# Line and neighbour projections made once in the opening and kept as tables, instead of in every token tile

## Chip, cores and metric

The kernel runs on one core of one Trainium2 chip. The metric is the device time of one execution in microseconds (us); for several runs it is their median. Engines: PE (TensorE, with its weight loads as PEld), DVE (VectorE), ACT (ScalarE), POOL (GpSimd), SP (SyncE, which here only issues transfers). "PEclk" is the granted clock of PE as a share of the full one: 1.00 is 2.4 GHz, 0.50 is 1.2 GHz.

## The reference

```python
xn = layernorm(x)                              # x: 8192 x 256, fp32
keep = first 64 positives of each row of adj   # adj: 8192 x 8192, int32
cnt = keep.sum(axis=1)
nb_mean = keep @ xn / maximum(cnt, 1)
xj = leaky_relu(nb_mean @ W_nb.T + b_nb)
xi = leaky_relu(xn @ W_line.T + b_line)
x = x + xi + where(cnt > 0, xj, 0)
xf = layernorm(x)
probs = softmax(xf @ gate_w.T + adaptive_bias) # 64 experts, top 8, capacity 512
x = x + moe(xf, probs) + shared_expert(xf)     # both silu(xf@w1)*(xf@w3)@w2, 256 -> 512 -> 256
```

This is the sense of it, shortened. A row of `adj` has about two positives on average.

## The kernel before

The work has three phases, one after the other.

**Opening.** x comes in 8 chunks of 8 sub-tiles of 128 rows. DVE makes the layer-norm statistics and a Newton root, ACT normalises each sub-tile (L567), and SP stores every chunk to the table `xn_d` in DRAM (L375). PE does nothing here. The transfer of the first 4 MB tile of `adj` is issued after chunk 3, that of the second only when all of `xn_d` is stored (L393), since both phases use the same buffers.

**Token tiles.** 64 tiles of 128 rows go through a software pipeline; in pipeline step i an engine does a different stage of tiles i+1, i, i-1, i-2, i-3 and i-4. Tiles 8 to 59 run in a hardware loop with four steps in its body, the others are written out. Each engine runs its own list in order, with semaphores between them:

- ACT: sign of the next tile (L582, 8192 columns, with a sum along the row), exp of tile i-3 (L594), its tanh, copies of PE's results (`sums_t` L607, `z_sb` L613, `h_t` L619, `ranks_sb` L624), three DMA issues (L626 ranks, L630 rows, L635 base of the output), zeros for `near` (L575), copy `xf_t` (L644).
- DVE: find (L815), which looks for the first eight positives of a row (8200 columns), then neg_max, the leaky line and neighbour terms (`lz_sb`, L893), their sum with x (L897, L904), the second layer norm, routing, and the gated hidden values of the shared expert (`u_sb` L981, `g_sb` L987). Rows with more than eight positives are found again in a branch (three tiles here).
- POOL: eight indirect gathers of 128 rows from `xn_d` into `near` (L479).
- PE: transposes of the tile's own rows (L1148), 32 matmul instructions in fp32 that sum the eight gathered rows, times 1/cnt in `mean_diag`, into a transposed mean (L1153), bias and the two projections (L1162, L1165), ranks (L1174, L1176), transposes of `g_sb` (L1182), the shared expert's output y (L1188), transposes of the normalised row (L1198), gate (L1204, L1206) and hidden layer h (L1216).
- SP: the next tile of `adj`, and 128 rows each of x and `xn_d` (L404, L405).

**Experts.** From about 1464 us on each expert gathers its rows and runs its products in split fp32r (L1248 to L1250). The change does not touch this phase.

Of the kernel before, what the change touches and what calls it, by code (L numbers as in the profile page):

```python
# [65 lines left out]
def graph_moe_kernel(nc, x, adj, w_nb_t, b_nb, w_line_t, b_line, gate_t, gate_b,  # L66
# [36 lines left out]
    xn_d = nc.dram_tensor("xn_d", (T, D), fp32, kind="Internal").ap()  # L103
# [4 lines left out]
    with ctx:  # L108
# [11 lines left out]
        ones_row = sb("ones_row", [1, P])  # L120
        zeros = sb("zeros", [P, CQ * ROW])
# [4 lines left out]
        w_line_sb = sb("w_line_sb", [P, DC, D])  # L126
        w_nb_sb = sb("w_nb_sb", [P, DC, D])
        gate_sb = sb("gate_sb", [P, DC, E])
        gate_b_sb = sb("gate_b_sb", [1, E])
        bias_sb = sb("bias_sb", [1, 2 * D])  # L130
# [19 lines left out]
        def tsb(name, shape, dt=fp32):  # L150
# [14 lines left out]
        x_sb = tsb("x_sb", [P, 4, D])  # L165
        xn_sb = tsb("xn_sb", [P, 4, D])
        sums_t = tsb("sums_t", [P, 2 * DC, P])
        cnt1 = tsb("cnt1", [P, 1])
        inv_cnt = tsb("inv_cnt", [P, 1])
        any_nb = tsb("any_nb", [P, 4, 1])  # L170
        mean_diag = tsb("mean_diag", [P, P])
        z_sb = tsb("z_sb", [P, 2 * D])
        lz_sb = tsb("lz_sb", [P, 2 * D])
# [32 lines left out]
        LN_OUT = 4  # L206
        ln_out = [adj_sb[:, 1, s * NQ * D:(s + 1) * NQ * D].bitcast(fp32)
                  .rearrange("p (q d) -> p q d", q=NQ) for s in range(LN_OUT)]
# [24 lines left out]
        ps_sums = bank[0][:, :].rearrange("p (c t) -> p c t", c=2 * DC)  # L233
        ps_z = bank[1]
# [21 lines left out]
        ln_written = sem("ln_written")  # L256
        ln_stored = [sem(f"ln_stored{s}") for s in range(LN_OUT)]
        adj_in = [sem(f"adj_in{s}") for s in range(2)]
        x_in = [sem(f"x_in{s}") for s in range(4)]
        xn_in = [sem(f"xn_in{s}") for s in range(4)]  # L260
# [13 lines left out]
        sums_copied = sem("sums_copied")  # L274
        proj_done = sem("proj_done")
        z_copied = sem("z_copied")
        z_read = sem("z_read")
# [3 lines left out]
        x1_link = sem("x1_link")  # L281
        xf_done = sem("xf_done")
# [59 lines left out]
        N_W = 11  # L342
# [3 lines left out]
        xn_ln = xn_d.rearrange("(p q) d -> p q d", p=P)  # L346
# [7 lines left out]
        def _(sp):  # L354
            def ln_load(c):

                if c >= LN_IN:
                    sp.wait_ge(ln_written, c - LN_IN + 1)
                sp.dma_start(ln_in[c % LN_IN], x_ln[:, c * NQ:(c + 1) * NQ, :]).then_inc(ln_x_in[c % LN_IN], 16)
# [3 lines left out]

            sp.wait_ge(c_pool, N_POOLC)
# [7 lines left out]
            for c in range(CHUNKS):  # L372

                sp.wait_ge(ln_written, c + 1)
                sp.dma_start(xn_ln[:, c * NQ:(c + 1) * NQ, :], ln_out[c % LN_OUT]).then_inc(ln_stored[c % LN_OUT], 16)  # L375
                if c + LN_IN < CHUNKS:
                    ln_load(c + LN_IN)
                if c == 3:
                    adj_load(Tile(0, 0))
            for dst, src in ((w_line_sb, w_line_t), (w_nb_sb, w_nb_t), (gate_sb, gate_t),  # L380
                             (ws1_sb, ws1), (ws3_sb, ws3), (ws2_sb, ws2)):
                sp.dma_start(dst[:, :, :], src.rearrange("(k p) n -> p k n", p=P)).then_inc(weights_in, 16)
            sp.dma_start(gate_b_sb[:, :], gate_b.rearrange("(a n) -> a n", a=1)).then_inc(weights_in, 16)
            for part, src in enumerate((b_line, b_nb)):
                sp.dma_start(bias_sb[:, part * D:(part + 1) * D], src.rearrange("(a n) -> a n", a=1))\
                  .then_inc(weights_in, 16)

            sp.dma_start(rows_d[T:T + C, :].rearrange("(p q) n -> p (q n)", p=P), zeros[:, :])\
# [3 lines left out]
            for s in range(LN_OUT):  # L392
                sp.wait_ge(ln_stored[s], 16 * (CHUNKS // LN_OUT))  # L393
            adj_load(Tile(0, 1))

            def step(i, valid):
                if not valid(0):
                    return
                if i.at_least(2):
                    adj_load(i)  # L400
                if i.at_least(4):
                    sp.wait_ge(xf_done, i.n - 3)
                    sp.wait_ge(sums_done, i.n - 3)
                sp.dma_start(x_sb[:, i.slot(4), :], x[bass.ds(i.n * P, P), :]).then_inc(x_in[i.slot(4)], 16)  # L404
                sp.dma_start(xn_sb[:, i.slot(4), :], xn_d[bass.ds(i.n * P, P), :]).then_inc(xn_in[i.slot(4)], 16)  # L405
# [44 lines left out]
        def _(pool):  # L450
# [20 lines left out]

            rounds = pool.alloc_register("pool_more_rounds")
            pool.reg_mov(rounds, 0)
            for s in range(LN_OUT):
                pool.wait_ge(ln_stored[s], 16 * (CHUNKS // LN_OUT))

            def gather(out_ap, idx_ap, signal):

                pool.indirect_dma_start(out=out_ap, out_offset=None, in_=xn_d,  # L479
# [80 lines left out]
        def _(act):  # L560

            for c in range(CHUNKS):
                act.wait_ge(ln_scaled, c + 1)
                if c >= LN_OUT:
                    act.wait_ge(ln_stored[c % LN_OUT], 16 * (c // LN_OUT))
                for q in range(NQ):
                    last = act.activation(ln_out[c % LN_OUT][:, q, :], ln_in[c % LN_IN][:, q, :], ACT.Identity,  # L567
                                          scale=ln_rstd[:, c % 2, q:q + 1], bias=ln_shift[:, c % 2, q:q + 1])
                last.then_inc(ln_written, 1)
# [772 lines left out]
```

## Time and profile before

| | |
|---|---|
| median of 3 runs | 2635.52 us (2634.78 to 2636.53) |
| the profiled execution | 2638.02 us, its span 2636.3 us |
| opening, to the first find | 61.12 us |
| first to fourth find | 63.95 us |
| fourth find to last find (60 steps) | 1252.11 us |
| last find to first expert product | 86.90 us |
| experts | 1172.22 us |

The stretches are cut at the starts of DVE's find instructions (L815), which mark the pace of the token tiles. The profiled execution took 2638.02 us, 2.5 us more than the median of the runs, and 1.7 us of it lie outside the span.

### The profile page before, as it was taken

The numbers are of one execution on the slowest core, as the hardware profiler recorded it, in microseconds if no ns is written. First come the engines' busy times: TensorE is split into PE (matmuls) and PEld (weight loads), VectorE is DVE, ScalarE is ACT, GpSimd is POOL, SyncE is SP. The second block draws the span as 40 slices with busy tenths as digits, with TensorE's granted clock in tenths as the row PEclk, the third lists the DMA queues.
The fourth block names the chain that finished last, engine by engine and source line by source line (L and its number), as shares of the span: only waits on it lengthen the run. The fifth ranks groups of instructions, "written<-read, shape, count | busy, mean of one in ns | idle before, by whom it ended". The sixth has DMA issues, their size and how long they took to land.

```text
span 2636.3 us, 41749 instructions
## 1 busy us (share of the span) xinstructions
PE 2181.7 (83%) x11969; PEld 1718.4 (65%) x11969; DVE 1946.8 (74%) x4442; ACT 1457.5 (55%) x1859; POOL 1320.5 (50%) x1065
## 2 busy tenths in 40 slices
PE   0388848788478847888887799999999999999997
PEld 0255525555355525555554688888888888888886
DVE  6588878888888878888984566766766766766763
ACT  6466636665366536656661455555555555555553
POOL 0343334434344434344441366766766766766664
PEclk9899979999799979999998899999999999999998
DMA  8866736676467646767741566666666666666663
GB/s 350 336 267 252 281 121 266 250 281 236 151 253 280 235 152 253 269 245 260 276 172 38 170 161 156 149 163 153 149 164 154 148 164 154 147 164 154 149 162 39
DMA packets 209534, 522.21 MB, mean 198 GB/s; under 512 B 50851, under 2 KB 152674, under 8 KB 199127
## 3 DMA queue, kind: packets, MB, share of 16 engines
q1 hardware_dynamic: 110854, 408.14, 41.3%
q0 software_dynamic: 74880, 92.55, 18.8%
q10 hardware_dynamic: 23632, 19.95, 2.3%
q14 instruction: 144, 1.17, 0.1%
q8 instruction: 24, 0.39, 0.1%
HBM read 510.74 MB, written 63.06 MB: 218 GB/s over the span
## 4 chain that ended last, share of the span: by engine, by line
PE 67%; issue 13%; DVE 6%; DMA 4%; ACT 4%; ACTq 3%; POOL 1%; DVEq 1%; POOLq 0%; SPq 0%
PE bank L1248 14%; PE bank L1250 14%; PE bank L1249 14%; PE bank L1216 7%; PE bank L1153 6%; PE bank L1165 3%; PE bank L1283 2%; DMA near<-xn_d,idx 2%; DVE idx L815 2%; PE bank L1162 2%; PE bank L1204 1%; PE bank L1182 1%; ACT sums_t L607 1%; DVE idx_more L837 1%; ACTq L626 1%
## 5 line engine op out<-in xcount | busy, mean ns | idle before, releaser
L479 POOL DMA_INDIRECT near<-xn_d,idx x512 | 513.2, 1002 | 797.9 <-DVE idx L815 590.6
L815 DVE FIND_INDEX8 idx<-ones,sign_sb 128x8 uint32<-128x8200 bf16 x64 | 556.4, 8693 | 0.0
L530 POOL DMA_INDIRECT gathered<-rows_d,slot_ids x256 | 333.4, 1303 | 350.2 <-issue 265.6
L550 POOL DMA_INDIRECT out<-y_sb,add_ids x256 | 446.6, 1744 | 105.4 <-issue 85.9
L582 ACT ACTIVATE sign_sb<-adj_sb,minus_half 128x8192 bf16<-128x8192 int32 x64 | 455.2, 7112 | 22.6 <-DMA adj_sb<-in_adj 22.6
L1248 PE MATMUL bank<-slots_high,w_high 128*128 128x512 f32 x1024 | 407.0, 397 | 1.9 <-DVE w_low L1065 1.9
L1250 PE MATMUL bank<-slots_high,w_low 128*128 128x512 f32 x1024 | 401.1, 392 | 0.0
L1249 PE MATMUL bank<-slots_low,w_high 128*128 128x512 f32 x1024 | 400.5, 391 | 0.0
L663 ACT ACTIVATE silu<-bank 128x512 f32<-128x512 f32 x256 | 151.8, 593 | 442.7 <-PE bank L1250 442.7
L1071 DVE TENSOR_TENSOR eh_sb<-silu,bank 128x512 f32<-128x512 f32 x256 | 175.3, 685 | 258.7 <-ACT silu L663 258.7
L1216 PE MATMUL bank<-ws_sb,xf_t 128*128 128x512 f32 x512 | 305.0, 752 | 0.0
L1065 DVE TENSOR_TENSOR w_low<-w_sb,w_high 128x1024 fp32r<-128x1024 f32 x192 | 234.4, 1222 | 90.2 <-ACT w_high L683 89.5
L1248 PE MATMUL bank<-w_high,eh_high 128*128 128x256 f32 x1024 | 295.8, 289 | 2.8 <-issue 2.8
L1249 PE MATMUL bank<-w_low,eh_high 128*128 128x256 f32 x1024 | 290.5, 284 | 0.0
L1250 PE MATMUL bank<-w_high,eh_low 128*128 128x256 f32 x1024 | 290.2, 283 | 0.0
L1153 PE MATMUL bank<-mean_diag,near 128*128 128x128 f32 x2048 | 248.6, 280 | 13.6 <-DMA near<-xn_d,idx 13.3
L1153 PEld LDWEIGHTS bank<-mean_diag,near 128*128 128x128 f32 x2048 | 240.9, 196 | 16.0 <-DMA near<-xn_d,idx 16.0
L1250 PEld LDWEIGHTS bank<-slots_high,w_low 128*128 128x128 f32 x1024 | 193.3, 189 | 41.6
L1248 PEld LDWEIGHTS bank<-slots_high,w_high 128*128 128x128 f32 x1024 | 193.6, 189 | 40.2 <-DVE w_low L1065 2.1
L1249 PEld LDWEIGHTS bank<-slots_low,w_high 128*128 128x128 f32 x1024 | 193.9, 189 | 38.2
L1216 PEld LDWEIGHTS bank<-ws_sb,xf_t 128*128 128x128 f32 x512 | 116.7, 238 | 136.7 <-issue 135.4
L1248 PEld LDWEIGHTS bank<-w_high,eh_high 128*128 128x128 f32 x1024 | 197.1, 192 | 3.3 <-issue 3.2
(141 smaller groups left out, 3651.2 us busy)
## 6 DMA issues: line engine op xcount, KB each, us to landing
adj_sb<-in_adj SPq DMA_DIRECT2D x64, 4096.0 KB
w_sb<-in_w SPq DMA_DIRECT2D x192, 512.0 KB, 4.6
rows_d<-row ACTq DMA_DIRECT2D x64, 160.0 KB, 2.4
sign_sb<-in_x SPq DMA_DIRECT2D x8, 1024.0 KB, 8.0
xn_d<-adj_sb SPq DMA_DIRECT2D x8, 1024.0 KB, 7.9
x_sb<-in_x SPq DMA_DIRECT2D x64, 128.0 KB, 2.2
xn_sb<-xn_d SPq DMA_DIRECT2D x64, 128.0 KB, 2.5
near<-xn_d,idx POOLq DMA_INDIRECT x512, 3.1
```

The source lines that it names most:

```text
L479: pool.indirect_dma_start(out=out_ap, out_offset=None, in_=xn_d, in_offset=bass.IndirectOffsetOnAxis(idx_ap, 0), bounds_check=T - 1, oob_i ...
L530: pool.indirect_dma_start(out=gathered[s][:, q, :], out_offset=None, in_=rows_d, in_offset=bass.IndirectOffsetOnAxis(slot_ids[t.slot(4)][: ...
L550: pool.indirect_dma_start(out=out, out_offset=bass.IndirectOffsetOnAxis(add_ids[t.slot(4)][:, q:q + 1], 0), in_=y_sb[t.slot(2)][:, q, :], ...
L582: act.activation(sign_sb[:, i.slot(2), 0:T], adj_sb[:, i.slot(2), :], ACT.Sign, bias=minus_half[:, :], scale=1.0, accum_out=sign_sum[:, i. ...
L815: dve.max_index(idx[s][:, :], ones8[:, :], sign_sb[:, s, :]).then_inc(idx_ready, 1)
L1065: return dve.tensor_tensor(low, value, high.bitcast(fp32), ALU.subtract)
L1071: dve.tensor_tensor(eh_sb[j % 2][:, :], silu_sb[j % 2][:, :], pe_h3[j % 2][:, :], ALU.mult)\
L1153: last = pe.matmul(ps_sums[:, DC + h, :], lhsT=near[:, s, k, h * P:(h + 1) * P], rhs=mean_diag[:, :], start=(k == 0), stop=(k == NBR - 1))
L1216: last = pe.matmul(ps[:, :], lhsT=xf_t[:, h, :], rhs=w[:, h, :], start=(h == 0), stop=(h == DC - 1))
L1248: pe.matmul(ps, lhsT=lh, rhs=rh, start=start, stop=False)
L1249: pe.matmul(ps, lhsT=lh, rhs=rl, start=False, stop=False)
L1250: return pe.matmul(ps, lhsT=ll, rhs=rh, start=False, stop=stop)
```

## The change

In the opening PE now projects each normalised sub-tile with both weight matrices: two transposes into PSUM, a high part rounded to fp32r by ACT and the remainder by DVE, then two bias products and six products of 512 columns (high times high, high times low, low times high, for two halves of the 256 inputs). The neighbour half is stored without its nonlinearity as table `nb_d`. The line half becomes x + leaky_relu(.), built by ACT (`rise`), DVE (`begin_line`) and POOL (an addition), and is stored as table `line_d`. The token tiles gather from `nb_d`; PE sums the eight gathered rows by products with the identity, ACT scales the sum by 1/cnt on its way out of PSUM, DVE makes the leaky part and adds the row of `line_d`. Transposes, projections, `mean_diag` and `any_nb` (the factor 0 for rows without neighbours) go. The three stores of a step are issued by SP instead of ACT.

```diff
@@ SP
+            for part, (w, b) in enumerate(((w_nb_t, b_nb), (w_line_t, b_line))):
...
+                sp.wait_ge(nb_copied, NQ * (c + 1))
+                sp.dma_start(nb_ln[:, c * NQ:(c + 1) * NQ, :], nb_out[c % LN_OUT]).then_inc(ln_stored[c % LN_OUT], 16)
...
+                sp.wait_ge(line_done, NQ * (c + 1))
+                sp.dma_start(line_ln[:, c * NQ:(c + 1) * NQ, :], line_out[c % LN_OUT]).then_inc(ln_stored[c % LN_OUT], 16)
...
             def step(i, valid):
...
+                if valid(-2):
+                    adj_load(i.back(-2))
+                if valid(-1):
+                    line_load(i.back(-1))
+                if valid(3):
+                    t = i.back(3)
+                    sp.wait_ge(ranks_copied, t.n + 1)
+                    sp.dma_start(ranks_d[:, bass.ds(t.n, 1), :].rearrange("e a p -> e (a p)"),
+                                 ranks_sb[:, t.slot(4), :]).then_inc(ranks_out[t.slot(4)], 16)
+                    sp.wait_ge(route_link, ROUTE * (t.n + 1))
+                    sp.dma_start(rows_d[bass.ds(t.n * P, P), :], row[t.slot(4)][:, :])\
+                      .then_inc(row_out[t.slot(4)], 16)
+                if valid(4):
+                    t = i.back(4)
+                    sp.wait_ge(base_done, t.n + 1)
+                    sp.dma_start(out[bass.ds(t.n * P, P), :], base[:, t.slot(2), :])\
+                      .then_inc(base_out[t.slot(2)], 16)
@@ ACT, opening
+            for n in range(NT + 2):
+                if n < NT:
+                    act.wait_ge(xt_done, n + 1)
...
+                    act.activation(xt_high[n % 2][:, :], ps_xt[n % 2], ACT.Copy).then_inc(xt_rounded, 1)
...
+                    act.activation(rise[m % 3][:, :], ps_proj[m % 3][:, D:2 * D], ACT.Relu, scale=0.99)\
+                       .then_inc(risen, 1)
...
+                    act.activation(nb_out[c % LN_OUT][:, q, :], ps_proj[m % 3][:, 0:D], ACT.Copy)\
+                       .then_inc(nb_copied, 1)
@@ ACT, token tiles
-                    act.activation(sums_t[:, :, :], ps_sums, ACT.Copy).then_inc(sums_copied, 1)
...
-                    act.activation(z_sb[:, :], ps_z[:, :], ACT.Copy).then_inc(z_copied, 1)
+                    act.activation(mean_sb[:, :], ps_sums, ACT.Copy, scale=inv_cnt[:, t.slot(2), :])\
+                       .then_inc(mean_done, 1)
@@ DVE, opening
+            def low_of_xt(n):
+                dve.wait_ge(xt_rounded, n + 1)
+                dve.tensor_tensor(xt_low[n % 2][:, :], ps_xt[n % 2], xt_high[n % 2][:, :].bitcast(fp32), ALU.subtract)\
+                   .then_inc(xt_split, 1)
...
+                dve.scalar_tensor_tensor(out=line_out[c % LN_OUT][:, q, :], in0=ps_proj[n % 3][:, D:2 * D], scalar=0.01,
+                                         in1=ln_in[c % LN_IN][:, q, :], op0=ALU.mult, op1=ALU.add)\
+                   .then_inc(line_begun, 1)
@@ DVE, token tiles
-                dve.tensor_scalar(mean_diag[:, :], ident[:, :], inv_cnt[:, :], None, ALU.mult)\
-                   .then_inc(nbr_ready, 1)
+                dve.nop().then_inc(nbr_ready, 1)
...
-                    dve.scalar_tensor_tensor(out=lz_sb[:, :], in0=ps_z[:, :], scalar=0.01, in1=z_sb[:, :],
-                                             op0=ALU.mult, op1=ALU.max).then_inc(z_read, 1)
...
+                    dve.scalar_tensor_tensor(out=nb_sb[:, :], in0=mean_sb[:, :], scalar=0.01, in1=mean_sb[:, :],
+                                             op0=ALU.mult, op1=ALU.max).then_inc(nb_done, 1)
...
+                    dve.tensor_tensor(x1[:, s4, :], line_sb[:, s4, :], nb_sb[:, :], ALU.add).then_inc(x1_done, 1)
@@ PE, opening
+                    pe.matmul(ps[:, :], lhsT=ones_row_r[:, :], rhs=bias_high[:, :], start=True, stop=False)
+                    pe.matmul(ps[:, :], lhsT=ones_row_r[:, :], rhs=bias_low[:, :], start=False, stop=False)
+                    pe.wait_ge(xt_split, m + 1)
+                    for h in range(DC):
...
+                        pe.matmul(ps[:, :], lhsT=high, rhs=w_high[:, h, :], start=False, stop=False)
+                        pe.matmul(ps[:, :], lhsT=high, rhs=w_low[:, h, :], start=False, stop=False)
+                        last = pe.matmul(ps[:, :], lhsT=low, rhs=w_high[:, h, :], start=False, stop=(h == DC - 1))
@@ PE, token tiles
+                    for k in range(NBR):
+                        pe.wait_ge(near_in[s][k], 16 * (t.round(2) + 1))
+                        last = pe.matmul(ps_sums, lhsT=ident[:, :], rhs=near[:, s, k, :],
+                                         start=(k == 0), stop=(k == NBR - 1))
```

The opening on PE is new. In the list of the changed kernel one sub-tile from the middle of it stands as follows (`near` is where the normalised sub-tile lies, `xt_high` and `xt_low` its transposed parts).

```order
L1218 MATMUL bank<-ident,near 128x128 [waits xt_split,ln_normed]
L1218 MATMUL bank<-ident,near 128x128
L1226 MATMUL bank<-bias_high,ones_row_r 128x512 [waits line_begun]
L1227 MATMUL bank<-bias_low,ones_row_r 128x512
L1232 MATMUL bank<-w_high,xt_high 128x512 [waits xt_split]
L1233 MATMUL bank<-w_low,xt_high 128x512
L1234 MATMUL bank<-w_high,xt_low 128x512
```

Behind these rows the last three come once more, for the second half of the inputs; then the next sub-tile's transposes. The transposes belong to the sub-tile after the one whose products follow.

On PE in a step of the token tiles, before, between the sums of the gathered rows and the transposes of `g_sb`:

```order
L1153 MATMUL bank<-mean_diag,near 128x128 [waits near_in0_7]
L1153 MATMUL bank<-mean_diag,near 128x128 x8
L1162 MATMUL bank<-bias_sb,ones_row 128x512 [waits z_read,sums_copied]
L1165 MATMUL bank<-w_line_sb,sums_t 128x256 x2
L1165 MATMUL bank<-w_nb_sb,sums_t 128x256 x2
L1174 MATMUL bank<-before,mask 64x128 [waits ranks_copied,mask_done]
L1176 MATMUL bank<-ones_bf,mask_sum 64x128 [waits mask_summed]
L1182 MATMUL bank<-ident,g_sb 128x128 [waits xft_copied,g_done]
```

And in the changed kernel at the same place:

```order
L1261 MATMUL bank<-near,ident 128x256 [waits near_in0_6]
L1261 MATMUL bank<-near,ident 128x256 [waits near_in0_7]
L1270 MATMUL bank<-before,mask 64x128 [waits mask_done]
L1272 MATMUL bank<-ones_bf,mask_sum 64x128 [waits mask_summed]
L1278 MATMUL bank<-ident,g_sb 128x128 [waits xft_copied,g_done]
```

The projections, and with them the wait for ACT's copy of the sums, no longer stand ahead of the transposes of `g_sb`.

On SP one step of the changed kernel, where before only the `adj` load and two loads of 128 rows stood:

```order
L389 DMA adj_sb<-in_adj 128x8192 [waits sign_done]
L419 DMA line_sb<-line_d 128x256 [waits x1_done]
L431 DMA ranks_d<-ranks_sb 64x128 [waits ranks_copied]
L434 DMA rows_d<-row 128x320 [waits route_link]
L439 DMA out<-base 128x256 [waits base_done]
```

The load of `adj` for tile i+2 in step i now stands behind the three stores of step i-1 and their waits.

## Rows read from the trace of the kernel before

**Rows 1.** Page: the span; a group of DVE (busy, mean ns, idle before).

```profile
span 2636.3 us, 41749 instructions
...
L1065 DVE TENSOR_TENSOR w_low<-w_sb,w_high 128x1024 fp32r<-128x1024 f32 x192 | 234.4, 1222 | 90.2 <-ACT w_high L683 89.5
```

**Rows 2.** Stretch of the tile steps: time, busy by engine, PEclk, DMA share.

```profile
125.07:1377.18 1252.11, 951.61 (x4502) 642.55 (x4501) 1052.16 (x2623) 722.46 (x661) 504.27 (x504) 0.91 0.63 238
```

**Rows 3.** Waits of DVE, 125.07 to 1377.18: line, cause, us, times, longest.

```profile
...
DVE inv_sum L901 <- ACT e_sb L594: 49.2, 33, 2.7
DVE count L806 <- issue: 33.1, 12, 3.1
...
```

**Rows 4.** DVE, one step: start us, us, engine, line, op, tiles, idle before.

```profile
505.02 8.69 DVE L815 FIND_INDEX8 idx<-ones,sign_sb 128x8 uint32<-128x8200 bf16 x1
...
513.94 0.15 DVE L883 TENSOR_SCALAR neg_max<-mx 128x1 f32<-128x1 f32 x1
...
515.11 0.15 DVE L901 RECIPROCAL inv_sum<-e_sum 128x1 f32<-128x1 f32 x1
...
515.62 0.25 DVE L909 TENSOR_SCALAR probs<-e_sb,inv_sum 128x64 f32<-128x64 f32 x1
...
518.60 0.68 DVE L987 SCALAR_TENSOR_TENSOR g_sb<-u_sb,bank 128x512 f32<-128x512 f32 x1
...
520.76 0.29 DVE L871 TENSOR_SCALAR mean_diag<-ident,inv_cnt 128x128 f32<-128x128 f32 x1 [1.01 <-issue]
520.96 0.15 DVE L746 SCALAR_TENSOR_TENSOR root_sb<-root_sb 128x1 f32<-128x1 f32 x1
...
522.57 0.14 DVE L811 TENSOR_SCALAR any_nb<-count 128x1 f32<-128x1 f32 x1
...
522.70 8.69 DVE L815 FIND_INDEX8 idx<-ones,sign_sb 128x8 uint32<-128x8200 bf16 x1
```

**Rows 5.** DVE near the end of the tile steps.

```profile
...
1429.14 0.16 DVE L901 RECIPROCAL inv_sum<-e_sum 128x1 f32<-128x1 f32 x1 [0.47 <-ACT e_sb L594]
...
```

**Rows 6.** ACT in that step.

```profile
...
505.02 1.91 ACT L575 ACTIVATE near<-zeros 128x2048 f32<-128x2048 f32 x1 [1.86 <-issue]
506.83 0.37 ACT L644 ACTIVATE xf_t<-bank 128x256 f32<-128x256 f32 x1
...
514.20 0.30 ACT L594 ACTIVATE e_sb<-bank,neg_max 128x64 f32<-128x64 f32 x1
...
```

**Rows 7.** PE ahead of it.

```profile
501.72 0.66 PE L1182 MATMUL bank<-ident,g_sb 128*128 128x128 f32 x4 [0.46 <-DVE g_sb L987]
...
504.89 0.38 PE L1198 MATMUL bank<-ident,row 128*128 128x128 f32 x2
```

**Rows 8.** Waits of PE, 125 to 1377.

```profile
...
PE bank L1182 <- DVE g_sb L987: 6.7, 12, 0.7
...
```

**Rows 9.** Two stretches of L1188: time, PE busy, PEld busy, PEclk, DMA.

```profile
503.06:505.05 1.99, 1.99 (x8) 1.44 (x8) 1.00 0.12 28
1421.73:1425.51 3.78, 3.78 (x8) 2.52 (x8) 0.50 0.25 82
```

**Rows 10.** PE in an expert stretch: time, busy, PEclk, DMA.

```profile
1605.20:1608.39 3.19, 3.19 (x15) 1.00 0.64 131
```

**Rows 11.** The first normalisation of the opening.

```profile
...
13.39 1.58 ACT L567 ACTIVATE adj_sb<-sign_sb,ln_shift,ln_rstd 128x256 f32<-128x256 f32 x3 [11.22 <-DVE ln_shift L781]
...
```

**Rows 12.** ACT, second and third sign.

```profile
82.28 7.12 ACT L582 ACTIVATE sign_sb<-adj_sb,minus_half 128x8192 bf16<-128x8192 int32 x1 [19.79 <-DMA adj_sb<-in_adj]
...
94.15 7.12 ACT L582 ACTIVATE sign_sb<-adj_sb,minus_half 128x8192 bf16<-128x8192 int32 x1 [2.85 <-DMA adj_sb<-in_adj]
```

**Rows 13.** Waits of DVE, 0 to 125.07.

```profile
...
DVE mean_diag L871 <- PE bank L1153: 8.9, 1, 8.9
...
```

**Rows 14.** DVE and PE behind the last tile.

```profile
1403.16 0.69 DVE L987 SCALAR_TENSOR_TENSOR g_sb<-u_sb,bank 128x512 f32<-128x512 f32 x1
...
1409.46 0.66 PE L1182 MATMUL bank<-ident,g_sb 128*128 128x128 f32 x4
```

More of the change, by code:

```diff
@@ L255, in graph_moe_kernel @@
         ln_scaled = sem("ln_scaled")
[L256 removed]
+        ln_normed = sem("ln_normed")
+        xt_done = sem("xt_done")
+        xt_rounded = sem("xt_rounded")
+        xt_split = sem("xt_split")
+        projected = sem("projected")
+        nb_copied = sem("nb_copied")
+        risen = sem("risen")
+        line_begun = sem("line_begun")
+        line_done = sem("line_done")
+        wp_in = sem("wp_in")
+        wp_rounded = sem("wp_rounded")
+        wp_split = sem("wp_split")
         ln_stored = [sem(f"ln_stored{s}") for s in range(LN_OUT)]
         adj_in = [sem(f"adj_in{s}") for s in range(2)]
[L259 to L260 removed]
+        line_in = [sem(f"line_in{s}") for s in range(4)]
         sign_done = sem("sign_done")
@@ L470, in _ @@
             pool.memset(minus_half[:, :], -0.5).then_inc(c_pool, 1)
+            for n in range(NT):
+                c, q = n // NQ, n % NQ
+                pool.wait_ge(line_begun, n + 1)
+                pool.wait_ge(risen, n + 1)
+                pool.tensor_tensor(line_out[c % LN_OUT][:, q, :], line_out[c % LN_OUT][:, q, :], rise[n % 3][:, :],
+                                   ALU.add).then_inc(line_done, 1)
             rounds = pool.alloc_register("pool_more_rounds")
@@ L560, in _, with ln_norm @@
         def _(act):
[L562 to L569, printed above, removed]
+            def ln_norm(n):
+                c, q = n // NQ, n % NQ
+                if q == 0:
+                    act.wait_ge(ln_scaled, c + 1)
+                if n >= 2:
+                    act.wait_ge(xt_done, n - 1)
+                act.activation(xn_ring[n % 2], ln_in[c % LN_IN][:, q, :], ACT.Identity,
+                               scale=ln_rstd[:, c % 2, q:q + 1], bias=ln_shift[:, c % 2, q:q + 1])\
+                   .then_inc(ln_normed, 1)
@@ L810, in find @@
                 link.did(dve.tensor_scalar(cnt1[:, :], count[:, :], 1.0, float(CAP), ALU.max, ALU.min))
-                link.did(dve.tensor_scalar(any_nb[:, i.slot(4), :], count[:, :], 1.0, None, ALU.min))
                 if i.at_least(2):
@@ L902, in graph_layer_and_route @@
                 if tg:
-                    g.wait()
-                    g.did(dve.scalar_tensor_tensor(out=x1[:, s4, :], in0=lz_sb[:, D:2 * D],
-                                                   scalar=any_nb[:, s4, :], in1=x1[:, s4, :],
-                                                   op0=ALU.mult, op1=ALU.add))
+                    dve.wait_ge(nb_done, tg.n + 1)
+                    dve.wait_ge(line_in[s4], 16 * (tg.round(4) + 1))
+                    dve.tensor_tensor(x1[:, s4, :], line_sb[:, s4, :], nb_sb[:, :], ALU.add).then_inc(x1_done, 1)
                 if tr:
```

254 lines of the change are left out of this document (140 added, 114 removed).

## The prediction

> **What bounds the kernel now.** I read the page first, for the phases, then the stretches cut at DVE's finds, then DVE's waits, then one step in the order of time on DVE, ACT and PE. The expert phase is not edited. In the 60 steps from the fourth find to the last one, 1252.11 us, DVE is busy for 1052 us and PE for 952 us at a mean granted clock of 0.91 [rows 2]. Without a disturbance the period from find to find is 522.70 − 505.02 = 17.68 us, and DVE has no gap in it but about 1 us of issue ahead of `mean_diag` [rows 4]. So DVE sets the pace, and two things lengthen a step: DVE waits 49.2 us in all, in 33 steps, for ACT's exp, and at 12 loop edges it loses 33.1 us to issue [rows 3].
>
> Why is exp late? It stands behind sign on ACT, sign behind `xf_t`, that behind PE's transposes of the row (L1198), y and the transposes of `g_sb` (L1182). In only 12 of the 60 steps did L1182 wait for `g_sb` itself [rows 8]; in the others DVE was ready and PE's list was not, since the sums, ACT's copy of them and the projections stand ahead of L1182. A second brake is on ACT: `xf_t` starts at 506.83, the moment `near`'s zeroing ends, although its transposes began at 504.89; the zeroing itself was held back 1.86 us by the issue of the three stores [rows 6, 7].
>
> **What the change costs: the opening.** Per sub-tile PE gets eight products of 512 columns in fp32r and two transposes. In the expert phase products of this shape start every 0.228 us at full clock: 14 begin in 3.19 us, and the fifteenth of the row had begun ahead [rows 10]. Two transposes take at most 0.38 us, less when the next work overlaps their end [rows 7]; I take 0.23. That is 8 × 0.228 + 0.23 = 2.05 us, and 64 of them 131 us. The other engines have less to do per sub-tile than this: ACT four passes over 256 columns, at 0.37 us for `xf_t` of that size and about 0.53 for a normalisation (three in 1.58 us) [rows 6, 11], about 1.65; DVE three passes over 256, one root step and its share of the aggregates, below 1.6 by the same sizes. POOL's addition of 256 columns has no near row; I take it as hidden, and it would set the pace only above 2.05 us.
>
> The first normalisation starts at 13.39 now [rows 11]. Ahead of the first product now come the rounding of the weights by ACT and its remainder by DVE; the remainder of a tile of that size takes 1.22 us [rows 1], and the rounding I take as long. With statistics of two chunks made first, I put the first product at 18 us (15 if the loads hide these, 22 if they don't). The products then end at about 150, ACT's first sign may start at 151.5, and the first find comes at 159, since a sign takes 7.12 us [rows 12] and a few short instructions follow.
>
> From there the ramp is shorter than before. The second `adj` tile may be loaded when both tables are stored, about 158.7; tiles of `adj` land 94.15 − 82.28 = 11.87 us apart [rows 12], so the third sign starts at 158.7 + 2 × 11.87 = 182.4. From that sign to the fourth find there were 125.07 − 94.15 = 30.92 us, of which 8.9 us were DVE waiting for PE's sums ahead of `mean_diag` [rows 2, 12, 13]. That wait has gone with `mean_diag`: 22.0 us stay. The fourth find then comes at 204.4, **79 us later** than before. I keep 75 (earlier landings) to 85 (the first load as slow as the 19.79 us wait shown [rows 12]).
>
> **What it gives: DVE.** From neg_max to probs there are 515.62 − 513.94 = 1.68 us [rows 4]. The leaky part is now 256 wide and one addition goes. inv_sum can't come before exp has ended; where it waited for that alone, it started 0.15 + 0.47 = 0.62 us after neg_max [rows 5]. What lies behind, inv_sum and one operation of 256 columns, takes 515.62 − 515.11 = 0.51 us as before [rows 4]. So 1.68 − 0.62 − 0.51 = 0.55 us are saved. `mean_diag` becomes an empty instruction: 520.96 − 520.76 = 0.20 us; the read of the flags ahead of it (1.01 us issue) stays. `any_nb` goes, at most 0.13 us to the find with another load between; I take 0.06 [rows 4]. Together 0.81 us, a period of 16.87 us, and **−49 us** over 60 steps (bounds 0.55 and 0.95 per step: −33 and −57).
>
> **The waits for exp.** L1182 no longer stands behind the projections, and `xf_t` no longer behind stores and zeroing. From L1182 to exp there were 514.20 − 501.72 = 12.48 us [rows 6, 7]. `xf_t` could start after its transposes, 0.38 us and a hand-over of 0.05, so 1.5 us earlier: 10.98. From neg_max to the end of `g_sb` there are 519.28 − 513.94 = 5.34 us [rows 4], less 0.55. The loop through PE and ACT is thus 4.79 + 0.05 + 10.98 = 15.8 us, while exp is wanted 0.26 us after a neg_max that comes every 16.87: 1.3 us of slack, where before there was none. The 49.2 us go: **−49 us**. New ones can come, **+15 us** by my choice: PE loses the projections, is done with the sums earlier (h starts 1.5 us sooner) and then has some 4 us with nothing but two rank products before `g_sb` is ready. y is what follows. Its eight records take 1.99 us at a granted clock of 1.00 and 3.78 us at 0.50, where PE had little work just ahead, behind the last tile [rows 9]. If y lies at half, 1.79 − 1.3 = 0.5 us a step are lost; in the 48 steps without a loop edge (there DVE's own 2.7 us cover it [rows 3]) that is 24 us. If the transposes of `g_sb` and of the row are slow too, 0.9 × (0.66 + 0.38) more [rows 7], 1.4 us a step or 69 us. Nothing is the lower end. I take y slow in about six steps of ten.
>
> The Trainium skill ("TensorE: Matmul & The Clock Gate", "HAM oscillation — how this bites in real kernels") says that gaps between groups of products bring back the half rate each time. By that rule the two clocks of [rows 9] would be met in every step, and the sum would take the 24 us or more.
>
> **SP and the tail.** ACT's three issues cost SP nothing that is waited for, with one exception: the load of `adj` for tile i+2 now stands behind the stores of the step before, whose last waits end with ACT's ranks. In the step shown these come behind `g_sb` (end 519.28) and two short copies, about 520.5 [rows 4]; the sign that needs the tile starts two periods after the one at about 507.1 (behind `xf_t` [rows 6]), at 507.1 + 33.7 = 540.8. That is 20 us, and a tile lands in 12 [rows 12]. Hidden; each microsecond beyond it would cost 60 us. Behind the last find `g_sb` ends at 1403.16 + 0.69, but L1182 starts at 1409.46, behind the projections [rows 14]: 5.6 us, **−6 us**.
>
> **Sum** against the profiled execution of 2638.02 us: +79 − 49 − 49 + 15 − 6 = −10, so 2628. It ran 2.5 us above the median of the runs, 2635.5: **2625.5 us** there. A measurement of this kernel can tell about 0.2%, 5.3 us, from no change.
>
> **Rivals.**
> - *The half clock in every step* (slower). Speaks for it: the gap on PE ahead of `g_sb` is new, and the mean clock in the steps is 0.91 already [rows 2]. Against it: in the step shown y runs at full clock [rows 9], though PE had waited for `g_sb` and `h_t` ahead of it. It decides from W = 79 − 49 − 49 − 6 = −25, so 25 us of new waits, 0.5 us a step, which is y alone at half in all 48 steps. With half of what the transposes add, about 0.95 us a step, 46 us: +21, 2656.
> - *The opening isn't paced by 2.05 us* (slower). A hand-over between PE, ACT and DVE that doesn't overlap, or POOL's addition, gives 2.5 us: 64 × 0.45 = +29, net +19, 2654. Against it: the transposes of one sub-tile stand ahead of the products of the one before, and no engine's sum comes near 2.
> - *No new waits at all*: −25, 2610. For it: 1.3 us slack. Against it: the gap before y.
> - *The change doesn't do what it says, SP holds `adj` back*: with loads 1 us too late on average +50, about 2685. Against it: 8 us of margin.
>
> **How the numbers follow.** The forecast with W from 5 to 24 us: 0.40 (2615 to 2634, of which 0.10 are within 0.2% of no change). No new waits: 0.12. Half clock everywhere: 0.23 (0.05 within). Slow opening: 0.17 (0.03 within). SP: 0.05. Others 0.03, on the slow side. Faster: 0.30 + 0.12 = 0.42; within 0.2%: 0.18; slower: 0.40. The range is 2604 (no waits, 5 us of the bounds of DVE's term and the opening) to 2664 (either slow rival with 10 us from the upper bounds); the forecast's own is 2615 to 2634.
>
> **What would show it.** The last product of the opening at about 150 and a pitch of 2.05 us per sub-tile; the first find at 159, the fourth at 204; undisturbed periods of 16.9 us; DVE's waits for exp near 15 us in all; L1278, the transposes of `g_sb`, starting at the end of `g_sb` in nearly all steps; granted clock of y; no wait of sign for `adj` after the ramp; the first expert product some 6 us nearer to the last find. A pitch above 2.4 us in the opening, or exp waits above 40 us, would make the forecast wrong.

## The result, and the profile after

The changed kernel takes 2670.07 us, median of 4 runs (2666.92 to 2675.72), against 2636.03 us for the kernel before: a ratio of 1.0125, 95% interval 1.0099 to 1.0152. It is slower by 1.3%, where 0.4% faster was forecast; the time lies above the range. The execution profiled took 2669.48 us.

The page's first line, and the stretches cut at the first, the fourth and the last find (L904) and at the end of the first expert products; the columns are those of [rows 2]:

```profile
span 2667.4 us, 39455 instructions
0.00:184.43 184.43, 160.81 (x640) 105.41 (x640) 92.23 (x373) 102.52 (x263) 50.43 (x81) 0.98 0.47 175
184.43:236.07 51.64, 16.96 (x37) 9.72 (x37) 31.24 (x41) 27.18 (x11) 22.16 (x22) 0.53 1.01 409
236.07:1410.10 1174.03, 824.22 (x2820) 534.75 (x2819) 999.31 (x2443) 682.62 (x602) 507.76 (x506) 0.82 0.64 245
1410.10:1495.20 85.10, 52.84 (x189) 32.73 (x187) 41.59 (x145) 14.70 (x34) 17.66 (x18) 0.72 0.25 78
```

The 60 steps between the fourth and the last find take 1174.03 us where they took 1252.11 [rows 2]: 78 us are gained, almost as forecast (83). All of it, and more, is spent ahead: the fourth find comes at 236.07 instead of 125.07, 111 us later, where 79 were forecast. PE's granted clock is 0.98 up to the first find, so the opening isn't slow for a low clock. One sub-tile of it on PE (start us, us, instruction):

```profile
102.29 0.38 PE L1218 MATMUL bank<-ident,near 128*128 128x128 f32 x2
102.60 0.49 PE L1226 MATMUL bank<-bias_high,ones_row_r 1*128 1x512 f32 x1
102.94 0.39 PE L1227 MATMUL bank<-bias_low,ones_row_r 1*128 1x512 f32 x1
103.26 0.51 PE L1232 MATMUL bank<-w_high,xt_high 128*128 128x512 f32 x1
103.60 0.40 PE L1233 MATMUL bank<-w_low,xt_high 128*128 128x512 f32 x1
103.83 0.40 PE L1234 MATMUL bank<-w_high,xt_low 128*128 128x512 f32 x1
104.07 0.39 PE L1232 MATMUL bank<-w_high,xt_high 128*128 128x512 f32 x1
104.30 0.40 PE L1233 MATMUL bank<-w_low,xt_high 128*128 128x512 f32 x1
104.53 0.40 PE L1234 MATMUL bank<-w_high,xt_low 128*128 128x512 f32 x1
104.77 0.38 PE L1218 MATMUL bank<-ident,near 128*128 128x128 f32 x2
```

From one pair of transposes to the next are 104.77 − 102.29 = 2.48 us; I had forecast 2.05. Four of the eight products start 0.31 to 0.34 us after the start of what stands ahead: the two bias products (L1226, L1227) and the two products behind them. The others start 0.23 to 0.24 apart, as in [rows 10]. The bias products have a left operand of one row (1\*128), all others one of 128. The waits of the weight loads in the opening (line, cause, us in total, times, longest) show the two places at which the height changes:

```profile
PEld bank L1232 <- issue: 23.0, 63, 0.4
...
PEld bank L1226 <- issue: 11.2, 64, 0.4
```

Here the weights of the first product after a change of height aren't loaded beside the product that runs, once 0.36 us and once 0.17 us per sub-tile.

Behind the opening, the third find waits 3.0 us for the sums of the first tile, and the fourth 2.3 us for those of the second. The gathers of the first tile were issued by 204.6:

```profile
203.56 1.00 POOL L521 DMA_INDIRECT near<-nb_d,idx  x1 [0.30 <-issue]
```

The last of them were taken by PE at 217.76, while `adj` was loading (DMA share 1.01 in this stretch, above). The two rows of DVE behind it are the waits of the finds:

```profile
217.76 1.22 PE L1261 MATMUL bank<-near,ident 128*128 128x256 f32 x2 [3.04 <-DMA near<-nb_d,idx]
```

```profile
219.09 0.09 DVE L904 MATCH_VALUE_LOAD idx<-ones,sign_sb 128x8 bf16 x1 [3.02 <-PE bank L1261]
...
235.99 0.09 DVE L904 MATCH_VALUE_LOAD idx<-ones,sign_sb 128x8 bf16 x1 [2.27 <-PE bank L1261]
```

In the steps, DVE's waits as in [rows 3], and the one of PE that answers to [rows 8]:

```profile
DVE root_sb L801 <- issue: 43.1, 40, 1.5
DVE count L896 <- issue: 32.3, 12, 2.9
...
DVE inv_sum L986 <- ACT e_sb L665: 29.4, 57, 2.0
```

```profile
PE bank L1278 <- DVE g_sb L1071: 65.6, 46, 1.9
```

PE's transposes of `g_sb` now wait for `g_sb` itself in 46 of 60 steps (12 before). And y mostly runs at the half clock: of its 60 groups of eight products in the steps, 50 took over 3.2 us, where before all 60 took under 2.3. One of them, and two short stretches, in the pause ahead of it and behind the pause (time, PE busy, PEclk, DMA share, GB/s); the sums of this step end at 655.70:

```profile
659.03 0.24 PE L1270 MATMUL bank<-before,mask 128*64 128x128 bf16 x1 [3.33 <-DVE mask L1018]
...
662.96 3.78 PE L1284 MATMUL bank<-ws_sb,h_t 128*128 128x256 f32 x8 [0.69 <-ACT h_t L686]
```

```profile
657.30:659.00 1.70, 0.00 (x0) 1.00 0.29 95
660.70:662.40 1.70, 1.12 (x4) 0.50 0.14 38
```

PE has nothing to do from 655.7 to 659.0; the clock is 1.00 in that pause and 0.50 behind it, while `g_sb` is transposed and y made. DVE's waits for exp go with it. Behind the 49 half-clock groups that can be set beside the exp of their own step, inv_sum waits 0.56 us on average, and behind the 7 at the full clock 0.12.

### The profile page after: what moved, and what is told of

Its sections match the earlier page's. It is cut to its first block, busy times and chain, and to the rows that moved or that the text cites. A ratio compares the mean times of both kernels' runs of the same rounds, so it can differ in the third digit from the quotient of the medians.

```text
span 2667.4 us, 39455 instructions
## 1 busy us (share of the span) xinstructions
PE 2207.6 (83%) x10817; PEld 1705.6 (64%) x10817; DVE 1945.9 (73%) x4380; ACT 1475.6 (55%) x1990; POOL 1310.9 (49%) x1129
## 4 chain that ended last, share of the span: by engine, by line
PE 60%; issue 15%; DVE 11%; ACT 6%; DMA 5%; POOL 2%; DVEq 1%; POOLq 0%; ACTq 0%; SPq 0%
PE bank L1344 14%; PE bank L1346 13%; PE bank L1345 13%; PE bank L1284 6%; ACT sign_sb L653 4%; DMA near<-nb_d,idx 4%; DVE idx L904 3%; PE bank L1379 2%; PE bank L1232 2%; PE bank L1278 1%; PE bank L1234 1%; PE bank L1233 1%; ACT h_t L686 1%; PE bank L1226 1%; POOL near L521 1%
## 5 line engine op out<-in xcount | busy, mean ns | idle before, releaser
L521 POOL DMA_INDIRECT near<-nb_d,idx x512 | 515.8, 1007 | 654.0 <-DVE idx L904 497.8
L904 DVE FIND_INDEX8 idx<-ones,sign_sb 128x8 uint32<-128x8200 bf16 x64 | 556.4, 8694 | 0.0
L572 POOL DMA_INDIRECT gathered<-rows_d,slot_ids x256 | 288.0, 1125 | 405.9 <-DVE slot_ids L1136 296.3
L592 POOL DMA_INDIRECT out<-y_sb,add_ids x256 | 432.5, 1690 | 107.3 <-issue 86.0
L1261 PE MATMUL bank<-near,ident 128*128 128x256 f32 x1024 | 255.4, 395 | 84.4 <-DMA near<-nb_d,idx 83.6
L1261 PEld LDWEIGHTS bank<-near,ident 128*128 128x128 f32 x1024 | 193.8, 194 | 161.7 <-DMA near<-nb_d,idx 107.9
L1312 PE MATMUL bank<-ws_sb,xf_t 128*128 128x512 f32 x512 | 268.8, 673 | 0.0
L1284 PE MATMUL bank<-ws_sb,h_t 128*128 128x256 f32 x512 | 213.7, 590 | 43.9 <-ACT h_t L686 43.9
L1284 PEld LDWEIGHTS bank<-ws_sb,h_t 128*128 128x128 f32 x512 | 148.5, 304 | 93.1 <-ACT h_t L686 62.4
```

Of the source, the lines that this page charges most:

```text
L521: pool.indirect_dma_start(out=out_ap, out_offset=None, in_=nb_d, in_offset=bass.IndirectOffsetOnAxis(idx_ap, 0), bounds_check=T - 1, oob_i ...
L572: pool.indirect_dma_start(out=gathered[s][:, q, :], out_offset=None, in_=rows_d, in_offset=bass.IndirectOffsetOnAxis(slot_ids[t.slot(4)][: ...
L592: pool.indirect_dma_start(out=out, out_offset=bass.IndirectOffsetOnAxis(add_ids[t.slot(4)][:, q:q + 1], 0), in_=y_sb[t.slot(2)][:, q, :], ...
L904: dve.max_index(idx[s][:, :], ones8[:, :], sign_sb[:, s, :]).then_inc(idx_ready, 1)
L1261: last = pe.matmul(ps_sums, lhsT=ident[:, :], rhs=near[:, s, k, :], start=(k == 0), stop=(k == NBR - 1))
L1284: last = pe.matmul(ps_y, lhsT=h_t[:, h, :], rhs=ws2_sb[:, h, :], start=(h == 0), stop=(h == IC - 1))
```

## The experiments

**1. Full height for the bias products.** The two products of one row become products of 128 rows with zeros.

```diff
-        bias_in = tsb("bias_in", [1, 2 * D])
+        bias_in = tsb("bias_in", [P, 2 * D])
...
-                    pe.matmul(ps[:, :], lhsT=ones_row_r[:, :], rhs=bias_high[:, :], start=True, stop=False)
-                    pe.matmul(ps[:, :], lhsT=ones_row_r[:, :], rhs=bias_low[:, :], start=False, stop=False)
+                    pe.matmul(ps[:, :], lhsT=ones_full_r[:, :], rhs=bias_high[:, :], start=True, stop=False)
+                    pe.matmul(ps[:, :], lhsT=ones_full_r[:, :], rhs=bias_low[:, :], start=False, stop=False)
```

> The changed kernel; only its two bias products of the opening use all 128 rows of PE (a left operand of ones, 128 by 128, and bias tiles that are zero but for row 0) instead of one row. The changed kernel's opening runs at 2.45 us per sub-tile at full clock, 0.40 more than forecast. Theory A: a product of another tile shape than the one ahead costs about 0.1 us more; with one shape for all eight products the pitch falls to about 2.1 us, the first find comes at about 163 instead of 184, and the kernel takes about 22 us less than the changed one, near 2648. Theory B: the extra time is hand-over between engines (PE's waits on semaphores ahead of the bias and the first split product): the pitch stays at 2.4 to 2.5 and the time within 5 us of 2670.

Measured: one execution of 2643.68 us, 26 less than the changed kernel's median. PE in its opening:

```profile
78.80 0.38 PE L1225 MATMUL bank<-ident,near 128*128 128x128 f32 x2
78.94 0.48 PE L1233 MATMUL bank<-bias_high,ones_full_r 128*128 128x512 f32 x1
79.25 0.39 PE L1234 MATMUL bank<-bias_low,ones_full_r 128*128 128x512 f32 x1
79.48 0.40 PE L1239 MATMUL bank<-w_high,xt_high 128*128 128x512 f32 x1
...
80.87 0.38 PE L1225 MATMUL bank<-ident,near 128*128 128x128 f32 x2
```

A sub-tile now takes 80.87 − 78.80 = 2.07 us, and the first find comes at 161.34 instead of 184.43. The work has grown (128 rows instead of one) and the time fell. Theory A holds, and theory B doesn't: the semaphores on which PE waits ahead of these products are all still in its list, and the two waits of the weight loads shown above are gone. Here too the second bias product starts 0.31 us after the first. Of the four late starts above, the change of height thus makes 0.17 and 0.03 us at the two bias products, and 0.09 and 0.10 at the two behind them.

**2. No bias products.** The kernel leaves the biases of both projections out.

```diff
-                    pe.matmul(ps[:, :], lhsT=ones_row_r[:, :], rhs=bias_high[:, :], start=True, stop=False)
-                    pe.matmul(ps[:, :], lhsT=ones_row_r[:, :], rhs=bias_low[:, :], start=False, stop=False)
...
-                        pe.matmul(ps[:, :], lhsT=high, rhs=w_high[:, h, :], start=False, stop=False)
+                        pe.matmul(ps[:, :], lhsT=high, rhs=w_high[:, h, :], start=(h == 0), stop=False)
```

> The changed kernel without the two bias products of the opening (the biases are left out of the result; row contents change a little, shapes don't). Theory A (shape changes cost): two products and two changes go, the pitch falls from 2.45 to about 1.7, first find at about 137, time near 2622. Theory B (hand-overs): only two products of 0.23 go, pitch about 2.0, first find about 156, time near 2640. If something other than PE then sets the pace, it shows as PE waiting.

Measured: 2612.47 us in one execution; the first find at 131.70, and between the transposes at 78.69 and 80.30 there are 1.61 us. Theory A again. Even at this pitch no other engine sets the pace: behind the first sub-tile PE waits for none in the opening.

**3. One bias product.** Experiment 1 with both parts in one tile.

```diff
+            dve.tensor_tensor(bias_high[32:33, :], bias_in[32:33, :], bias_high[32:33, :].bitcast(fp32), ALU.subtract)
...
-                    pe.matmul(ps[:, :], lhsT=ones_full_r[:, :], rhs=bias_low[:, :], start=False, stop=False)
```

> The changed kernel with one bias product of full height per sub-tile instead of two of one row: high part in row 0, remainder in row 32 of one tile, ones on the left. Theory A: seven products of one shape, 7 x 0.228 + 0.3 = 1.9 us a sub-tile, first find at about 150, time about 34 us below the changed kernel, near 2636, that is no difference to the kernel before. Theory B: pitch 2.2, first find at 169, time near 2654, slower than before by 0.7%.

Measured: 2626.10 us, median of 10 runs; ratio to before 0.9958 (0.9942 to 0.9973). The first find is at 146.31. The pitch:

```profile
79.46 0.38 PE L1225 MATMUL bank<-ident,near 128*128 128x128 f32 x2
79.59 0.47 PE L1233 MATMUL bank<-bias_high,ones_full_r 128*128 128x512 f32 x1
79.91 0.39 PE L1238 MATMUL bank<-w_high,xt_high 128*128 128x512 f32 x1
...
81.29 0.38 PE L1225 MATMUL bank<-ident,near 128*128 128x128 f32 x2
```

That is 1.83 us, less than theory A's 1.9, and the kernel is 0.4% faster than before, where theory A saw no difference. It is the gain that was forecast for the change, but by another sum: the forecast counted eight products a sub-tile, and this kernel has seven. With eight of one height (experiment 1) it isn't reached.

**4. The stores alone.** The kernel before, with the three stores issued by SP in the order of the changed kernel, and taken from ACT's step.

```diff
+                if valid(-2):
+                    adj_load(i.back(-2))
+                if valid(-1):
+                    row_load(i.back(-1))
+                if valid(3):
+                    t = i.back(3)
+                    sp.wait_ge(ranks_copied, t.n + 1)
...
-                    act.dma_start(ranks_d[:, bass.ds(t.n, 1), :].rearrange("e a p -> e (a p)"),
```

> The kernel before with one part of the change alone: ranks, rows and base are stored by SP in the order of the changed kernel, ACT issues no transfers in a step; projections stay in the tiles. Theory C: the late exp of before comes from ACT being held up between h_t and xf_t by the three issues and the zeroing behind them; with xf_t 1.5 us earlier, h and the sums end earlier, the projections are done when g_sb is, DVE's waits for exp fall from 49 to below 15 us and the opening stays as it was: about 2597, 1.5% faster than before. Rival D: the projections ahead of the transposes of g_sb make exp late; then the waits stay above 30 us and the gain is below 15 us.

Measured: 2636.75 us, ratio 0.9992 (0.9965 to 1.0019): no change that can be told. The waits of DVE and of PE from its fourth to its last find:

```profile
DVE inv_sum L906 <- ACT e_sb L611: 36.5, 12, 4.7
```

```profile
PE bank L1158 <- DMA near<-xn_d,idx: 65.4, 32, 3.3
...
PE bank L1187 <- DVE g_sb L992: 6.6, 11, 0.7
```

L1187 is what was L1182. It still waits for `g_sb` in 11 of 60 steps only. Now the sums wait for the gathers (65.4 us in 32 steps, where before it was 7.2 in 4), and the projections stand behind the sums as before. Rival D's numbers hold and theory C's time falls. Part of theory C is seen all the same: exp is late in 12 steps instead of 33, but there by up to 4.7 us instead of 2.7. In one of the 12 the sums wait 3.2 us for a gather, the projections follow them, and the transposes of `g_sb` start behind both. So taking ACT's issues away gains no time while the projections stay where they are.

**5. The order on PE.** The kernel before, with SP's stores and the projections behind the transposes of the row.

```diff
                     last.then_inc(xft_done, 1)
+                if valid(1):
+
+                    t = i.back(1)
+                    pe.wait_ge(sums_copied, t.n + 1)
...
+                    last.then_inc(proj_done, 1)
```

> The kernel before, no tables and no work moved to the opening: SP issues the three stores as in the changed kernel, and PE makes the bias and the two projections of a step behind the transposes of the row instead of ahead of the transposes of g_sb; ACT copies z_sb behind sign. All work is the same as before. Theory G: of the 78 us that the changed kernel gains in the tile steps, the part that is not DVE's shorter list (60 x 0.81 = 49 us at most) comes from the projections and the stores leaving the chain from the sums to sign, and can be had without the tables. Then the waits for exp fall from 49 to below 15 us and the time is about 2600, 1.3% below before, the opening unchanged (first find at 61). Rival H: the chain is held by the gathers that land late, and by the z copy that now delays exp; the waits stay above 35 us and the time within 0.3% of before.

Measured: 2629.33 us, ratio 0.9981 (0.9956 to 1.0005), which can't be told from before. The steps of its profiled execution take 1238.57 us, 13.5 less than before; that execution took 2617.18 us, 12 less than the median. The waits for exp are gone from DVE's list, but the copy of z is late in their place:

```profile
DVE lz_sb L898 <- ACT z_sb L611: 21.0, 25, 1.7
```

Theory G was too large: with all its work still in the tiles the kernel gets at most 13 of the 78 us. Rival H has the time right, and the late copy of z, but not that the waits for exp stay.

**6. The same with the stores on ACT.** Experiment 5 without SP's part.

```diff
+                    act.dma_start(ranks_d[:, bass.ds(t.n, 1), :].rearrange("e a p -> e (a p)"),
+                                  ranks_sb[:, t.slot(4), :]).then_inc(ranks_out[t.slot(4)], 16)
```

> As before_sp_and_order, but the stores stay on ACT: only the projections move on PE and the z copy on ACT. Theory G in its strict form (both parts are needed, since either one alone still holds the chain): gain below 12 us, exp waits above 35 us, as with the stores alone. If the projections alone held the chain: near 2605.

Measured: 2662.80 us, ratio 1.0090 (1.0064 to 1.0115): slower than before. DVE waits 57.2 us, in 44 steps, for the copy of z:

```profile
DVE lz_sb L893 <- ACT z_sb L594: 57.2, 44, 2.2
```

No gain from the order alone, as theory G said; that it costs 1% was in neither, and the waits for exp, expected above 35 us, are gone here too. Experiments 5 and 6 differ in SP's part alone (the stores, and where SP's loads stand beside them), and by 33 us: with the projections moved, that part is worth something. ACT's zeroing of `near` stands idle for issue 107.6 us in the steps here, and not at all in experiment 5; sign comes behind it, and the copy of z behind sign.

**7. PE kept busy.** Experiment 3, with three more fp32 products of 512 columns ahead of the sums in each step.

```diff
+                    for _ in range(3):
+                        pe.matmul(bank[1][:, :], lhsT=ident[:, :], rhs=ws1_sb[:, 0, :], start=True, stop=True)
```

> The kernel with one bias product (bias_one), and in each step three further fp32 products of 512 columns (identity by a weight tile, into a bank nobody reads) ahead of the sums of the gathered rows, 2.8 us of PE work that fills part of PE's gap ahead of g_sb and nothing else. Theory E: in the changed kernel y runs at the half clock since PE has nothing to do between the sums and the transposes of g_sb, and this is what DVE's 30 us of waits for exp come from. Then y goes back to 1.99 us in most steps, the waits fall below 12 us, and the kernel is about 20 us faster than bias_one: near 2606, ratio 0.988. Theory F: the clock is low but the waits come from elsewhere (gathers that land late, loop edges): y faster, waits still above 25, time as bias_one (0.996). If the extra products themselves get in the way, the waits grow and the time is above bias_one.

Measured: 2623.68 us, ratio to before 0.9955 (0.9930 to 0.9979); experiment 3 had 0.9958. The clock in the steps rises from 0.80 to 0.89, as the two stretches from the fourth to the last find show (that of experiment 3 first):

```profile
197.80:1375.22 1177.42, 836.89 (x2816) 540.23 (x2816) 999.99 (x2442) 682.76 (x602) 508.81 (x506) 0.80 0.64 245
```

```profile
196.18:1367.96 1171.78, 911.23 (x3180) 567.08 (x3179) 998.92 (x2442) 683.85 (x602) 508.17 (x506) 0.89 0.64 246
```

y is at full clock in 33 of 60 groups (14 of 60 without the filling). DVE's waits for exp are 30.7 us in experiment 3 and here

```profile
DVE inv_sum L993 <- ACT e_sb L672: 26.3, 56, 4.2
```

The time is as theory F said, and theory E's waits below 12 us did not come. But theory E's cause is there: of the 56 steps in which y can be set beside the exp that follows it, inv_sum waits over 0.25 us in 2 of 30 with y at the full clock, and in 23 of 26 with y at half. What the filling gave back, 4.4 us of waits and 5.6 us of steps (1177.4 to 1171.8, within what runs differ by), stands for the 19 groups that it brought to the full clock; what the filler itself costs isn't taken apart. At the same rate all 46 slow groups of experiment 3 would be some 14 us, an estimate. A third of the 30 us are no lateness: in about half of the steps inv_sum stands 0.17 to 0.22 us behind the last thing it has to do, since `nb_sb` ahead of it is shorter than exp; 56 times 0.2 are 11 us.

**8. The stores back on ACT.** The changed kernel with this part undone.

```diff
-                    sp.dma_start(rows_d[bass.ds(t.n * P, P), :], row[t.slot(4)][:, :])\
+                    act.dma_start(rows_d[bass.ds(t.n * P, P), :], row[t.slot(4)][:, :])\
```

> The changed kernel with one part undone: the three stores of a step are issued by ACT again, all else stays. If the issues on ACT hold up the zeroing of near and xf_t by 1.5 us a step as forecast, that is more than the slack left beside y at half clock, and the exp waits rise from 29 to about 29 + 48 x 1.2 = 90 us: near 2725, 2% slower than the changed kernel. If xf_t has to wait for y and the transposes of the row anyway at half clock, the issues are hidden behind y's extra 1.8 us: time within 8 us of the changed kernel's 2670.

Measured: 2735.14 us, ratio to before 1.0381 (1.0362 to 1.0401). The number is near what the first case gave, but its cause isn't the one named there. The waits for exp did not rise; idle time put down to issue did (compare with those of the changed kernel above):

```profile
DVE count L895 <- issue: 79.3, 12, 6.9
DVE root_sb L800 <- issue: 62.9, 40, 3.4
...
DVE inv_sum L985 <- ACT e_sb L652: 27.5, 44, 1.4
```

At a loop edge DVE now stands still for up to 6.9 us instead of 2.9, with nothing late on another engine. What differs there is the load: SP, without the stores and their waits ahead of it, issues the 4 MB of `adj` 6.9 us before the gap begins, at all 12 edges; in the changed kernel it comes 1.4 to 2.6 us after. One such gap here, and one in the changed kernel (time, DVE busy, PEclk, DMA share, GB/s):

```profile
503.49:510.21 6.72, 0.01 (x1) 0.75 0.97 367
```

```profile
498.56:501.22 2.66, 0.00 (x2) 0.50 0.28 84
```

The DMA share in the gap doesn't tell the two kinds apart: over the 12 gaps it is 0.87 to 0.99 here, but 0.28 to 0.93 in the changed kernel, whose gaps are all short.

**9. Only the load earlier.** The changed kernel, stores on SP, with `adj` issued one place ahead in SP's list.

```diff
-                if valid(-2):
-                    adj_load(i.back(-2))
+                if valid(-3):
+                    adj_load(i.back(-3))
```

> The changed kernel; only SP's list is shifted so that the 4 MB load of adj is issued right behind the sign that frees its buffer, ahead of the three stores of the step and their waits (about 5 us earlier); the stores stay on SP. With the stores back on ACT the exp waits stayed at 27.5 us, but DVE's idle time at the 12 loop edges, shown as issue, rose from 32 to 79 us and that at the reads of the flags from 43 to 63 us; there too adj was loaded earlier, and the DMA engines were 72 to 102% busy during such an edge, against 27% in the changed kernel. Theory I: what DVE waits for at an edge comes by DMA and is held up by the adj traffic; then early loads alone bring the edges back to about 79 us and the kernel is some 45 to 65 us slower than the changed one, near 2725. Theory J: the issues on ACT cost it; then the early loads change nothing (2670 within 8) or help a little.

Measured: 2735.74 us, ratio to before 1.0392 (1.0371 to 1.0413), as in experiment 8, and the same rows:

```profile
DVE count L898 <- issue: 80.7, 12, 7.3
DVE root_sb L803 <- issue: 63.2, 40, 3.0
...
DVE inv_sum L988 <- ACT e_sb L667: 30.0, 56, 1.4
```

The load is issued 6.9 to 8.5 us before the gap at all 12 edges. Theory I's time holds: the early load alone costs the 66 us, while the two rows of issue grow by 48 and 20, and ACT's issues cost nothing that is seen beside it. That what DVE waits for comes by DMA stays an inference from this order.

## Why the prediction was wrong

Against the sum of 2628 us the profiled execution took 41 us more: 32 of them up to the fourth find, 5 in the steps, 4 behind the last find.

- **The opening's pitch: here the forecast failed.** The step reads "8 × 0.228 + 0.23 = 2.05 us": it took the price of a product in a run of like products for all eight. Two of the eight have a left operand of one row, and at each change of height the weights are not loaded beside the product that runs; measured 2.48 us, above the 2.4 that the forecast itself named as a sign of being wrong. With one height it is 2.07, and the first find comes at 161.3 where 159 was forecast (experiment 1). Of 25 us too many at the first find, 23 go with that edit alone. The rival of a slow opening had the right size (2.5 us) and the wrong causes: no hand-over between engines, and POOL's addition takes 0.74 us and is hidden. The Trainium skill ("TensorEngine Tiling (Array Packing)", "Tiling Modes") says that a change of the tiling mode drains TensorE. The trace fits that rule, with 0.4 us per pair of changes between one row and 128, but it doesn't record the tiling mode, so that the change of height is such a change is not shown. The lead ahead of the first product was 15.8 us where I had 18.
- **The ramp.** 51.6 us from the first to the fourth find where I had 45.4. The third sign came 24.0 us behind the first find (23.4 in the sum), but the fourth find 27.6 us behind that sign, where 22.0 were put. The step "that wait has gone with `mean_diag`" is wrong: PE's sums still wait for gathers that land late beside `adj`, and DVE's wait moved to the third and the fourth find, 5.3 us together.
- **DVE's shorter list** was right: 0.81 us a step forecast, 49 us; DVE's busy time in the steps fell from 1052.16 to 999.31 us, and undisturbed periods are 16.9 us (236.07 to 252.95).
- **The waits for exp** came out at 29.4 us where I had 15, but about 11 of them are no lateness and stand in the 0.62 us of DVE's term already; 18 against 15 remain. That the projections held up L1182 was right: with them moved it waits for `g_sb` itself in 40 of 60 steps (experiment 5), with the stores alone moved in 11 (experiment 4). ACT's issues gained no time by themselves (experiment 4) and cost none beside the early load (experiments 8 and 9), but with the projections moved in the kernel before, the stores on ACT go with 33 us more (experiments 5 and 6). The half clock of the first rival came, in five steps of six where I had six of ten. Its price for y alone, 0.5 us a step, is near the 0.44 us by which the waits behind slow and fast y differ; that the time came back in the same measure is not shown (experiment 7).
- **SP's list** I had put down as hidden, with 8 us of margin for the load. The margin was there: sign waited for `adj` in the ramp only. But the forecast took over the short loop edges of the kernel before [rows 3] without a reason why they should stay short. In that kernel the load is issued 1.2 to 2.0 us after the gap begins, and in the changed kernel the stores ahead of it keep it there; issued 6.9 us ahead of the gap, it lengthens every edge, and the tile steps take 1240 us (experiment 8). The 66 us are thus not a part of the 78 gained but a loss that did not come, and that the steps came out near the forecast is luck in this part.
- **The tail** gave 2 us instead of 6. L1278 no longer stands behind projections there, and waits for `g_sb` itself; the clock behind the last find fell from 0.81 to 0.72. Why the other 4 us did not come stays open.

## What to carry to other kernels

Price a product by its neighbours: a bias in two products of one row between products of 128 cost 0.87 us a sub-tile (experiment 2), of which 0.41 are the two changes of height, and padding it with zeros, or putting both parts into one such product, brought the first find 23 and 38 us forward here. Work moved from a place where another engine hides it to a place where its own engine is the bound costs its whole time; ask there for each instruction's shape, not only for their number. And when a transfer is moved in its queue, look at where it then falls in the lists of the other engines: here, issued ahead of DVE's loop edges instead of in them, it made each of them about 4 us longer.

## What the runs showed of the hardware

- A loop edge costs DVE 2.5 to 3.1 us in the kernels before and after, where a 4 MB load is issued 1.2 to 2.6 us after the gap begins, and 5.8 to 7.3 us where it is issued 6.9 to 8.5 us ahead (12 edges in each kernel). A busy DMA in the gap is not enough: in one gap of the kernel before the share was 1.15, and the gap 3.1 us. The profile's page lists a DMA queue of kind "instruction" (134 packets, 1.10 MB in the changed kernel), so I take it that the instructions behind the edge come by that way; that this is what is late was not measured by itself.
- Two changes of height in a run of ten PE instructions (from 128 rows to one and back) cost 2.48 − 2.07 = 0.41 us, though the one-row products read less; the delay shows at the product at the change and, on the way back to 128 rows, as much at the one behind it (0.17 and 0.03 us, then 0.09 and 0.10).
- An fp32 addition of two tiles of 128 by 256 takes POOL 0.74 us, where I had no row for it.
